# Last feed-forward phase: ScalarE scales the down product, GpSimd adds the residual row, in place of one VectorE operation

## The edit

VectorE no longer makes y for rows 0 to 14. ScalarE scales the down product into y (`scale_row`) between the scaling of h and the rounding of its second half, and GpSimd adds x_res to y at the head of the next tile, before it multiplies gate and up. The store of y waits for GpSimd's sum. GpSimd's addition of the down bias to x_res moves from behind the products to behind the rounding of h. VectorE's product scale (`dequant_h`) moves from between the first and second half to just before `h_chain`. Row 15 keeps the VectorE operation.

```diff
--- before.py
+++ after.py
@@ -776,8 +776,8 @@
         y_nbias = t.sb("y_nbias", [P, 1]) if crossbar else None
         y, ynT = t.sb("y", [P, D]), t.sb("ynT", [P, KC, P])
 
-    full = t.sems("full", "xqT gate up hqT_lo hqT y" + (" ynT" if not biased else ""))
-    done = t.sems("done", "xqT gate up hqT_lo hqT_hi y" + (" ynT" if not biased else ""))
+    full = t.sems("full", "xqT gate up y" + (" ynT" if not biased else " hqT_lo hqT"))
+    done = t.sems("done", "xqT gate up y" + (" ynT" if not biased else " hqT_lo hqT_hi"))
     turned = t.sems("turned", "x lo hi") if crossbar else None
     loaded = t.sems("loaded", "const bias x res gate up down")
     init_done, ident_ready = t.sem("init_done"), t.sem("ident_ready")
@@ -786,6 +786,7 @@
     lny = t.sems("lny", "stats mom var rstd yn" + (" nb" if crossbar else "")) if not biased else None
     hs = t.sems("h", "max top step inv dq hq_f hq" + (" prod silu" if biased else "") + (" hq1" if crossbar else ""))
     res_ready = t.sem("res_ready") if biased else None
+    y_summed = t.sem("y_summed") if skew else None
     stored, storedT = t.sem("stored"), t.sem("storedT") if not biased else None
 
     x_t = src.rearrange("(t p) n -> t p n", p=P)
@@ -889,7 +890,10 @@
                 sp.dma_start(d["xnT"][n - 2], ynT[:, :, :]).then_inc(storedT, 16)
             row = n - 2 if skew else n - 1
             if 0 <= row < NT:
-                sp.wait_ge(done["y"], row + 1)
+                if skew:
+                    sp.wait_ge(y_summed, row + 1)
+                else:
+                    sp.wait_ge(done["y"], row + 1)
                 sp.dma_start(out_t[row], y[:, :]).then_inc(stored, 16)
             if n == 0 or row >= 0:
                 if row + 1 < NT:
@@ -1158,6 +1162,14 @@
                 act.wait_ge(full["ynT"], row)
             act.activation(yn[:, :], y[:, :], ACT.Identity, bias=y_nbias[:, :], scale=y_rstd[:, :]).then_inc(lny["yn"], 1)
 
+        def scale_row(row):
+
+            act.wait_ge(full["y"], row + 1)
+            act.wait_ge(hs["dq"], row + 1)
+            if row > 0:
+                act.wait_ge(stored, 16 * row)
+            act.activation(y[:, :], y_ps, ACT.Identity, scale=h_dq[:, :]).then_inc(done["y"], 1)
+
         def crossbar_tile(n, k, between):
             front, mid, late, _, prep = parts(k)
             if front:
@@ -1189,6 +1201,8 @@
                 act.wait_ge(hs["inv"], n + 1)
                 for half_no in range(2):
                     act.activation(hid(h, half_no), hid(h, half_no), ACT.Identity, bias=magic, scale=h_inv[:, :]).then_inc(hs["hq_f"], 1)
+                if skew and n > 0:
+                    scale_row(n - 1)
                 if skew and n < NT - 1:
                     act.wait_ge(hs["hq_f"], 2 * n + 2)
                     if n > 0:
@@ -1289,6 +1303,10 @@
             front, mid, _, _, prep = parts(n)
             if n == 0:
                 rstd_of(ln, moments, var, rstd, 3)
+            if skew and n > 1:
+                pool.wait_ge(done["y"], n - 1)
+                pool.wait_ge(res_ready, n - 1)
+                pool.tensor_tensor(y[:, :], y[:, :], x_res[:, :], ALU.add).then_inc(y_summed, 1)
             if skew:
                 if front:
                     for half_no in range(2):
@@ -1297,11 +1315,6 @@
                         if n > 0:
                             pool.wait_ge(hs["hq1" if half_no else "hq"], n)
                         pool.tensor_tensor(hid(h, half_no), hid(gate, half_no), hid(up, half_no), ALU.mult).then_inc(hs["prod"], 1)
-                if mid:
-                    pool.wait_ge(loaded["res"], 16 * n)
-                    if n == 1:
-                        pool.wait_ge(loaded["bias"], 16 * 3)
-                    pool.tensor_tensor(x_res[:, :], x_res[:, :], down_b[:, :], ALU.add).then_inc(res_ready, 1)
             if front and not (skew and n == NT - 1):
                 for half_no in range(1 if skew else 2):
                     pool.wait_ge(hs["hq_f"], 2 * n + half_no + 1)
@@ -1310,6 +1323,11 @@
                         pool.wait_ge(turned["hi"], 16 * n)
                     pool.tensor_tensor(hid(hq, half_no), hid(h, half_no), magic.unsqueeze(2).broadcast_to([P, 2, Q4]),
                                        ALU.subtract).then_inc(hs["hq1" if half_no else "hq"], 1)
+            if skew and mid:
+                pool.wait_ge(loaded["res"], 16 * n)
+                if n == 1:
+                    pool.wait_ge(loaded["bias"], 16 * 3)
+                pool.tensor_tensor(x_res[:, :], x_res[:, :], down_b[:, :], ALU.add).then_inc(res_ready, 1)
             if n + 3 < NT:
                 rstd_of(ln, moments, var, rstd, n + 4)
             if not skew:
@@ -1516,15 +1534,12 @@
             front, _, _, next_x, prep = parts(n)
             if front:
                 gate_biased(n, 0, n)
-            if n > 1:
-                y_row(n - 2)
             if front:
                 up_biased(n, 0)
             if n == 0:
                 x_moments(2)
-            if n > 0:
-                dequant_h(n - 1, n > 1)
             if not front:
+                dequant_h(n - 1, True)
                 y_row(n - 1)
                 return
             gate_biased(n, 1, n)
@@ -1533,6 +1548,8 @@
             if prep:
                 x_scale(n + 2, 2)
             h_max_of(n, 1)
+            if n > 0:
+                dequant_h(n - 1, n > 1)
             h_chain(n)
             if next_x:
                 dequant_x(n + 1)
```

## The program it belongs to

```python
# B, S, D = 8, 256, 512 (2048 rows); four stages, each on the layer norm of x
x = x + _L0_xattn_ref(_layernorm(x), ...)   # linear attention
x = x + _L0_ffn_ref(_layernorm(x), ...)
x = x + _L1_xattn_ref(_layernorm(x), ...)   # softmax attention
x = x + _L1_ffn_ref(_layernorm(x), ...)     # the last phase, hidden width 2048
...
def bit_linear(x, w, b):
    gamma_x = jnp.clip(jnp.max(jnp.abs(x), axis=-1, keepdims=True), 1e-05, None)
    scale_x = 127.0 / gamma_x
    x_dq = jnp.clip(jnp.round(x * scale_x), -128.0, 127.0) / scale_x
    ...
    gamma_w = jnp.clip(jnp.mean(jnp.abs(w)), 1e-05, None)
    w_dq = jnp.clip(jnp.round(w / gamma_w), -1.0, 1.0) * gamma_w
    ...
    return jnp.einsum('bsd,hd->bsh', x_ste, w_ste) + b
gate = jax.nn.silu(bit_linear(x, gate_w, gate_b))
val = bit_linear(x, val_w, val_b)
return bit_linear(gate * val, out_w, out_b)
```

## Baseline

| | before |
|---|---|
| median of 3 runs | 1733.09 us (1727.68 to 1733.93) |
| profiled execution, own time | 1736.09 us |
| profiled span | 1734.3 us |
| VectorE (DVE) busy | 1255.7 us, 72% of the span |
| ScalarE (ACT) busy | 1031.4 us, 59% |
| GpSimd (POOL) busy | 822.8 us, 47% |
| TensorE (PE) busy | 1643.4 us, 95% |

### Profiler output for the unedited kernel

The page is one execution under the profiler, slowest core; times in us unless marked ns, Lnnn a source line. Parts: engine busy times, 40 slices in busy tenths (PEclk is TensorE's granted clock), DMA queues, the critical chain, the costliest instruction groups (busy, mean ns, idle before and its releaser), DMA issues.

```text
span 1734.3 us, 28222 instructions
## 1 busy us (share of the span) xinstructions
PE 1643.4 (95%) x9428; PEld 1322.7 (76%) x9428; DVE 1255.7 (72%) x2762; ACT 1031.4 (59%) x2063; POOL 822.8 (47%) x902
## 2 busy tenths in 40 slices
PE   7999999888877999999999999999999999889997
PEld 7999989644446898988888888888888898744343
DVE  4333566577766787797877878778788787769996
ACT  4654546266646565675665665656666566546764
POOL 1111111265566446365463554645646446337775
PEclk9999999899998999999999999999999999989999
DMA  8755565667653211214213124121133211245553
GB/s 294 277 232 199 221 271 230 236 167 205 162 141 140 86 62 54 92 50 146 74 49 97 49 76 145 50 86 60 49 98 122 86 61 48 96 145 123 123 126 94
DMA packets 168646, 222.05 MB, mean 128 GB/s; under 512 B 82896, under 2 KB 116688, under 8 KB 164176
## 3 DMA queue, kind: packets, MB, share of 16 engines
q1 hardware_dynamic: 168528, 220.58, 39.4%
HBM read 157.23 MB, written 44.96 MB: 117 GB/s over the span
## 4 chain that ended last, share of the span: by engine, by line
PE 53%; DVE 11%; POOL 5%; issue 4%; DMA 4%; SPq 2%; ACT 1%; DVEq 0%; POOLq 0%; ACTq 0%
PE c_A L65 17%; PE c_D L65 9%; PE c_C L65 5%; PE c_B L65 5%; PE c_B L1849 3%; PE c_C L1849 3%; POOL d_h L1299 2%; PE c_C L1840 2%; PE c_D L1840 2%; DMA b_hqT<-b_hq 2%; DVE d_up L1413 2%; PE b_ps L1025 2%; PE c_A L1840 2%; PE c_B L1840 1%; DVE d_gate L1409 1%
## 5 line engine op out<-in xcount | busy, mean ns | idle before, releaser
L2016 ACT ACTIVATE c_probs<-c_probs,c_n_bias,c_q_scale 128x384 f32<-128x384 f32 (+1 forms) x256 | 192.9, 756 | 172.8 <-DVE c_n_bias L2284 171.1
L2155 POOL TENSOR_TENSOR c_k_sse<-c_k_ss,c_consts 128x2 f32<-128x2 f32 x64 | 12.6, 197 | 436.0 <-DVE c_k_ss L2239 435.9
L2295 DVE TENSOR_SCALAR c_probs<-c_probs,c_p_inv 128x384 f32<-128x384 f32 (+1 forms) x256 | 104.6, 452 | 4.5
L65 PE MATMUL c_D<-c_wq_hi,c_xnT_hi 128*128 128x512 f32 x256 | 105.7, 413 | 0.0
L65 PE MATMUL c_D<-c_wq_hi,c_xnT_lo 128*128 128x512 f32 x256 | 100.4, 392 | 0.0
L65 PE MATMUL c_D<-c_wq_lo,c_xnT_hi 128*128 128x512 f32 x256 | 99.8, 390 | 0.0
L2235 DVE TENSOR_TENSOR c_oT_lo<-c_A,c_oT_hi 128x512 fp32r<-128x512 f32 x64 | 44.2, 691 | 73.0 <-ACT c_oT_hi L2030 72.9
L65 PE MATMUL c_A<-c_probsT_hi,c_v_hi 128*128 128x512 f32 x224 | 89.2, 398 | 0.2 <-DVE c_probsT_lo L2235 0.2
L65 PE MATMUL c_A<-c_probsT_hi,c_v_lo 128*128 128x512 f32 x224 | 88.6, 395 | 0.0
L65 PE MATMUL c_A<-c_probsT_lo,c_v_hi 128*128 128x512 f32 x224 | 88.5, 395 | 0.0
L2143 POOL TENSOR_TENSOR c_q_rows<-c_q_a,c_q_b 128x512 f32<-128x512 f32 x64 | 83.5, 1305 | 6.9 <-POOL c_q_b L2139 3.8
(11 more groups left out here) (304 smaller groups left out, 5761.3 us busy)
## 6 DMA issues: line engine op xcount, KB each, us to landing
a_ffn_raw<-in_ffn_w SPq DMA_DIRECT2D x8, 3072.0 KB, 17.2
a_ffn_raw<-in_ffn_w SPq DMA_DIRECT2D x8, 2496.0 KB, 10.3
c_raw_xn<-xnT SPq DMA_DIRECT2D x64, 256.0 KB, 3.3
c_raw_ctx<-in_ctxT SPq DMA_DIRECT2D x32, 512.0 KB, 4.8
c_x_res<-xw SPq DMA_DIRECT2D x32, 512.0 KB, 3.7
xw<-c_y SPq DMA_DIRECT2D x32, 512.0 KB, 3.2
ffn_ternary<-a_ffn_out SPq DMA_DIRECT2D x4, 1536.0 KB, 15.0
ffn_ternary<-a_ffn_out SPq DMA_DIRECT2D x4, 1248.0 KB, 8.5
```

The lines of the kernel that those rows point to most:

```text
L65: mm = pe.matmul(out, a, b, start=(k == 0), stop=(k == n - 1))
L2016: ins = act.activation(probs[:, u, j, 0:kb * P], probs[:, u, j, 0:kb * P], ACT.Exp, bias=n_bias[:, u, j:j + 1], scale=q_scale[:, u // 2, h ...
L2295: ins = dve.tensor_scalar(row, row, p_inv[:, u, j:j + 1], None, ALU.mult)
```

## Forecast, written ahead of the run

GpSimd's in-order loop was taken as the bound: 11.14 us plus 2.56 us of additions, 13.7 us against 11.29 us, about 2.5 us for 14 steps, 35 us, less 2 us; 1733 + 33 = 1766 us, range 1756 to 1776.

## Measured

New time over old: 1.0158, so slower.

| | before | after |
|---|---|---|
| median of 4 runs each | 1732.94 us (1727.68 to 1733.93) | 1761.38 us (1758.02 to 1761.99) |
| ratio on record (the two medians give 1.0164) | | 1.0158, 95% interval 1.0146 to 1.017 |
| profiled execution, own time | 1736.09 us | 1758.02 us |
| profiled span | 1734.3 us | 1756.2 us |
| VectorE busy, whole kernel | 1255.7 us | 1241.6 us |

The kernel became 28.4 us slower. VectorE's busy time fell by 14 us and the phase got longer all the same. In the profiled executions, from the first rounding of h on GpSimd (1552.02 us before, 1547.46 us after) to the end of the span are 182.3 us before and 208.7 us after: 26.4 us, nearly as much as the medians differ by, lie in the phase that was changed. The 4.6 us by which the two profiled executions differ ahead of it lie in phases that the change doesn't touch.

What follows compares the result with a forecast made beforehand.

Steps and rivals of the forecast that it cites:

- GpSimd's in-order loop: Last feed-forward phase: GpSimd's loop of products, wait, rounding and x statistics, 11.14 us, sets the period, 13.7 us with both additions.
- The rival, that y's way to the waiting up product got too long: Last feed-forward phase: ScalarE's y and the up product waiting for it set the period; the prediction gave it no chance.
- The size of a step: Each row tile of the last feed-forward phase: 13.7 us against 11.29 us, about 2.5 us more.
- 11.14 us for the loop: GpSimd per tile before: products 4.85 us, 3.25 us to the rounding, 3.04 us to the end of the next x's bias.
- 2 x 1.28 us for the additions: GpSimd's loop: bias addition behind the rounding and y sum ahead of the products, both paid in full, 2.56 us.
- the product scale ahead of the factor: VectorE's product scale, now ahead of the chain that gives ScalarE its factor, adds up to 0.2 us.
- The number of steps: Last feed-forward phase: 14 steps lengthened by about 2.5 us each, 35 us, less 2 us for the last two.
- two cheaper ones: Last two steps: no x statistics on GpSimd, about 1.1 us each, which gives back 2 us.
- The tail behind the last rounding: End of the kernel: the tail hardly changes.
- The strongest way to the other side: GpSimd adds in idle time, VectorE's 0.74 us comes off 14 times: 10 us, 1723 us; chance of faster 0.04.
- ScalarE's part: ScalarE's scaling of y and the product that waits for it stay inside GpSimd's longer loop; no size given.
- TensorE's clock: Upward risk: TensorE's longer gaps might cost it clock and lengthen the loop; no size or separate chance given.

## Review

### Why the prediction was right, and where a term was off

The prediction was 1766 us (1756 to 1776), slower, from GpSimd's in-order loop; the measured time is 1761.4 us.

**The main cause.** That GpSimd's in-order loop would set the new period was right. In the last feed-forward phase GpSimd runs a closed loop with every tile: multiply gate and up, wait for VectorE's maximum and ScalarE's scaling (3.2 us from the end of the products to the rounding), round, make the statistics of the next x, multiply again. The change put two additions of 1.28 us into the part of that loop without idle time: the residual-plus-bias addition, which had stood in the 3.2 us wait and cost nothing, and the new sum of y and the residual row. The period went from 11.3 to 13.4 us. With the bias addition alone moved back into the wait the kernel took 1743.4 us; with the y sum alone left out, 1744.0 us; so taking either one out of the loop gives back 17 to 18 us of the 28.4 us. With both out of it the kernel took 1737.2 us, 24.2 us less. That is less than the two single effects together, because at 11.61 us a tile another loop takes over (below).

**The rival, that y's way to the waiting up product got too long.** TensorE's wait for y did grow from 11.0 us to 30.3 us, and the chain of waits puts 18.6% of the phase on the line of TensorE's gate and up products, with the up product that y releases in every tile. With VectorE scaling y at its old place again, and the two additions left where the change put them, the kernel took 1760.9 us, with the same 13.36 us a tile: as slow as with ScalarE. TensorE's wait was 28.2 us there. The wait is a consequence.

**The size of a step: too high by 0.5 us.** The prediction added 11.14 us for the loop, 2 x 1.28 us for the additions and up to 0.2 us for the product scale ahead of the factor, 13.7 to 13.9 us; measured 13.36 us. Three terms were too large. The product scale cost nothing: from the end of the products to the rounding are 3.25 us before and 3.24 us after. In the trace after it starts at 1596.64 us and the next operation of the chain at 1596.76 us, though it is 0.20 us long, and from the start of the maximum to that next operation are 1.26 us, against 1.25 us before. The products took 4.67 us, not the 4.85 us of the row of before: there the second half started at 1591.68 us, 0.14 us after the end of the first (1589.18 + 2.36). And a GpSimd operation lengthens the loop by less than its duration, since the next one starts about 0.05 us before its end: from 1602.93 to 1604.16 us the y sum of 1.27 us cost 1.23 us.

**The number of steps.** The prediction had twelve steps lengthened by 2.5 us and two cheaper ones, by the x statistics that they don't have, 33 us in all; the phase grew by 26.4 us. Of the 14 steps between the 15 roundings the first was 11.18 us in both kernels, as neither addition stands in it yet. The next twelve took 13.38 us on average (1558.64 to 1719.21 us), against 11.36 us before, 2.02 us more each. The last was 12.41 us (1719.21 to 1731.62 us) against 11.19 us, cheaper as the prediction said. The tail behind the last rounding, which it said hardly changes, took 24.6 us instead of 23.6 us. So the twelve full steps are 5.8 us of the 6.6 us that the sum was too high.

**The strongest way to the other side: 10 us faster, 0.74 us off VectorE in each tile, if GpSimd took the additions in its idle time.** With ScalarE scaling y, nothing of it would have come. With the bias addition back in GpSimd's wait, the y sum left out and VectorE still relieved, the kernel took 1737.2 us, 1.0019 of before (1.0002 to 1.0037). The y operation had not vanished but gone into ScalarE's list, between h and the first silu, where it makes a loop of 5.01 us from h to GpSimd's products and 6.60 us from there to the next h, 11.61 us against the 11.3 us of before. Cutting that operation to 64 columns, 0.37 us shorter, cut the period by 0.37 us to 11.24 us and brought the time level with before (1733.5 us against 1734.6 us). GpSimd's loop with neither addition in it is about 12.14 - 1.23 = 10.9 us by the run without the sum, and ScalarE's with nothing of y in it about 11.24 - 0.29 = 10.95 us; both are estimates. So three loops lie within half a microsecond of each other, and by these estimates even a VectorE whose y operation went to no other engine would gain 0.3 to 0.4 us a tile and not 0.74. No run measured that: in each run here in which VectorE was relieved, ScalarE had at least 0.295 us of the work. The prediction gave ScalarE's part a single clause (that it stays "inside the longer loop") and no number. The clause held for the change as it was made, since GpSimd's loop was longer still, and would have failed for the faster outcome that it weighed.

**TensorE's clock.** The prediction named a fall of it, after longer gaps, as an upward risk. It did fall in some tiles, to a mean granted clock of 0.66 and 0.52 over two groups of up products, and cost nothing: the period was the same in tiles with slow and with full products (last section).

**How busy shares read here.** The view by stretches of one tile before and one after (length, busy time of PE, PEld, DVE, ACT, POOL, then granted clock):

```profile
1597.28:1608.47 11.19, 10.84 (x51) 4.79 (x50) 10.34 (x19) 7.78 (x9) 8.81 (x8) 1.00 0.53 126
```

```profile
1598.71:1612.07 13.36, 11.59 (x46) 4.96 (x47) 9.69 (x18) 8.22 (x10) 9.94 (x8) 0.87 0.42 108
```

Before, VectorE is busy 10.34 of 11.19 us and GpSimd 8.81, so VectorE looks like the engine to relieve. After, GpSimd bounds the tile although it is busy only 9.94 of 13.36 us, 74%: of the other 3.4 us, 3.24 are its wait for work that itself waits for GpSimd. The page "Perfetto Trace Analysis" of the Trainium skill, section "Identifying the Most-Contended Engine", says to find the bottleneck of VectorE, ScalarE and GpSimd by occupancy, and its section "Optimizing Scalar/DVE Operations" that work may be offloaded from a saturated VectorE to ScalarE or even GpSimd. The trace bears the first out as a description of before, but the runs here don't bear out a gain: VectorE was 92% busy in this tile, and moving its 0.74 us to ScalarE, with GpSimd's loop kept short, left the kernel no faster (1.0019 of before).

**The price of a GpSimd addition.** 128x512 float32 took 1.27 us here, 128x1024 2.36 us. The page "GPSIMD Engine Reference" of the Trainium skill, section "3.1 Elementwise — side-by-side cycle accounting", gives 4497 ns for a float32 addition of two inputs of 2048 elements; a quarter of that gives an estimate of 1.12 us for 512. The trace's 1.27 us is near it and decides.

### What to carry to other kernels

Before work is moved to another engine, write down for each engine the closed loop that it runs per tile, with its idle time, and see on which side of that idle time the moved operation lands: the same 1.28 us addition cost nothing inside the wait and 18 us over the phase behind it. Busy shares don't show this; a loop at 74% busy was the limit. Where several loops have nearly the same length, taking an operation off one engine gains at most the distance to the next loop, and splitting it over two others may lose; and a long wait that appears on TensorE is to be tested by shortening it before it is called the cause.

### What the runs showed of the hardware that was not expected

TensorE's clock fell inside some tiles, after its wait for y had grown. Stretches of the kernel after (columns as above, the granted clock is the number behind the five busy times):

```profile
1599.00:1600.40 1.40, 0.00 (x0) 0.00 (x0) 1.40 (x2) 1.40 (x3) 1.40 (x1) 1.00 0.00 0
1600.40:1603.00 2.60, 2.52 (x8) 1.02 (x9) 1.49 (x2) 1.92 (x2) 2.42 (x6) 0.66 0.47 88
1603.00:1606.00 3.00, 3.00 (x11) 1.20 (x10) 1.28 (x1) 1.76 (x2) 3.00 (x2) 0.73 0.76 186
1613.80:1615.70 1.90, 1.86 (x9) 0.91 (x10) 1.45 (x2) 1.88 (x2) 1.82 (x4) 1.00 0.26 51
```

After an idle time of 2.84 us the eight up products took 2.87 us instead of 1.89 us, and the mean granted clock of that stretch is 0.66, between the full level of 2.4 GHz (1.00) and the lower one of 1.2 GHz (0.50). In the slowest such group (3.45 us, from 1573.77) it is 0.52, nearly the lower level throughout. A tile after the products at 1600.48, behind 1.16 us of idle time, they took 1.89 us at the full clock. The length of this one idle time doesn't decide it alone. The timeline of TensorE after:

```profile
1573.77 3.45 PE L963 MATMUL d_ps<-d_w_up,d_xqT 128*128 128x512 bf16 x8 [2.84 <-ACT d_y L1171]
...
1613.84 1.89 PE L963 MATMUL d_ps<-d_w_up,d_xqT 128*128 128x512 bf16 x8 [1.16 <-ACT d_y L1171]
...
1654.15 1.89 PE L963 MATMUL d_ps<-d_w_up,d_xqT 128*128 128x512 bf16 x8 [2.85 <-ACT d_y L1171]
```

Of eight tiles with 2.84 to 2.86 us of idle time there, four had slow products (3.45, 2.87, 2.31 and 3.27 us) and four had 1.89 us; with VectorE scaling, one group behind 2.14 us of idle time took 3.54 us. What else decides is open. The period was 13.35 to 13.38 us in slow and in full tiles alike, as the way behind that product had time to spare (1.8 us in the tile above, 1.2 us in the slowest, where VectorE's up ended at 1578.53 and the second half of GpSimd's products began at 1579.74). The one longer period (13.58 us) isn't the clock's: the run with the bias addition moved back has the same 0.2 us in the same tile (12.35 against 12.15 us), and no slow product.

A single ScalarE operation on 512 columns of the down product took 0.665 us and on 64 columns 0.295 us; VectorE's took 0.74 us with the residual row added in the same operation (before) and 0.74 us without it (with VectorE scaling alone): the addition had been free there, and became a 1.27 us operation of its own on GpSimd.
